# A GNN kernel's second layer: the order of VectorE's work, list slots and the self term

**Profile.** One profiled execution on the slowest core, in us unless ns is written; L12 is line 12 of the kernel. 1 busy time (PEld: TensorE's weight loads), 2 busy tenths in 40 slices (PEclk: granted clock), 3 DMA queues, 4 the chain that ended last, 5 costly groups with the idle time before them and its releaser, 6 DMA issues.

```text
span 6669.6 us, 179384 instructions
## 1 busy us (share of the span) xinstructions
PE 4624.0 (69%) x37698; PEld 3684.0 (55%) x37699; DVE 4169.7 (63%) x17839; ACT 3982.5 (60%) x9925; POOL 4768.8 (72%) x4793
## 2 busy tenths in 40 slices
PE   2555665665566565556556667779898989898997
PEld 1444554544445444445444455756666667666667
DVE  4745555554555555455555566677777777777776
ACT  0555665665566566556656666567666666666672
POOL 6577777777777777777777776177777767777772
PEclk9877777787778787777878777699999999999996
DMA  2222222222222222222222222211111111111111
GB/s 68 44 39 39 40 41 41 40 41 39 39 41 41 40 41 40 39 40 41 41 40 41 40 41 37 46 26 27 29 27 27 27 27 27 27 26 28 26 27 29
DMA packets 664699, 243.07 MB, mean 36 GB/s; under 512 B 572106, under 2 KB 587764, under 8 KB 664002
## 3 DMA queue, kind: packets, MB, share of 16 engines
q0 software_dynamic: 152112, 158.10, 12.4%
q1 hardware_dynamic: 511989, 78.71, 6.7%
HBM read 221.91 MB, written 14.53 MB: 35 GB/s over the span
## 4 chain that ended last, share of the span: by engine, by line
issue 31%; PE 28%; DVE 16%; ACT 12%; ACTq 7%; DVEq 5%; POOL 1%; another core or an unknown queue 1%; SPq 0%; DMA 0%; POOLq 0%
PE MP L1318 6%; DVE acc L1184 5%; ACT rank_rows_t L1601 5%; PE MP L1511 3%; ACT L L1612 3%; PE MP L1500 3%; DVE rank_rows_t L1206 3%; DVEq L1172 3%; PE EDP L1397 3%; ACTq L1612 3%; PE EDP L1494 2%; ACTq L1582 2%; PE MP L1316 2%; PE HB L1494 1%; ACT acc L1593 1%
## 5 line engine op out<-in xcount | busy, mean ns | idle before, releaser
L629 POOL DMA_INDIRECT arena<-in_x_dram,idxg x3125 | 3073.4, 983 | 1021.2 <-issue 969.0
L681 POOL DMA_INDIRECT arena<-x_by_node,pair x1589 | 1616.4, 1017 | 596.7 <-issue 476.9
L943 DVE SCALAR_TENSOR_TENSOR L<-iota,loT,EDP 128x128 f32<-128x128 f32 x3136 | 958.7, 342 | 710.2 <-PE EDP L1397 704.4
L1316 PE MATMUL MP<-zrow 1*99 1x512 bf16 x782 | 348.2, 445 | 1303.0 <-DVE U L966 841.9
L1500 PE MATMUL MP<-arena 128*128 128x192 bf16 x9457 | 1205.6, 248 | 0.3 <-ACT arena L1697 0.3
L1592 ACT ACTIVATE acc<-MP 99x511 f32 x782 | 466.6, 597 | 1185.1 <-PE MP L1318 1040.7
L1318 PE MATMUL MP<-U,L 128*99 128x128 f32 x6256 | 1040.1, 318 | 0.0
L1697 ACT ACTIVATE arena<-EDP 128x392 bf16<-128x392 f32 x1536 | 765.3, 499 | 380.8 <-PE EDP L1494 363.9
L1318 PEld LDWEIGHTS MP<-U,L 128*99 128x99 f32 x6256 | 850.5, 193 | 205.5 <-issue 205.5
L1500 PEld LDWEIGHTS MP<-arena 128*128 128x128 bf16 x9457 | 868.1, 99 | 167.4 <-issue 8.6
L1697 ACT ACTIVATE arena<-HB 128x392 bf16<-128x392 f32 x1536 | 742.1, 497 | 314.4 <-PE HB L1494 303.4
(11 more groups left out here) (285 smaller groups left out, 5872.7 us busy)
## 6 DMA issues: line engine op xcount, KB each, us to landing
arena<-in_x_dram,idxg POOLq DMA_INDIRECT x3125
L<-in_edge_attr_dram SPq DMA_DIRECT2D x781, 64.0 KB
arena<-x_by_node,pair POOLq DMA_INDIRECT x1589, 2.5
tile_lists<-lsb SPq DMA_DIRECT2D x25, 128.0 KB, 2.5
acc<-in_x_dram SPq DMA_DIRECT2D x1, 3104.0 KB
pair<-tile_lists SPq DMA_DIRECT2D x96, 32.0 KB
arena<-in_x_dram SPq DMA_DIRECT2D x13, 224.0 KB
x_by_node<-arena SPq DMA_DIRECT2D x13, 224.0 KB
```

Of the source, the lines that this page charges most:

```text
L629: g.indirect_dma_start(Gt[:, half * BT + k * GT + j, :], None, x[:, :], bass.IndirectOffsetOnAxis(ap=idxg[:, half, k * GT + j:k * GT + j + ...
L681: g.indirect_dma_start(ring[:, s % 2 * GT + j, :], None, x1_dram[:, :], bass.IndirectOffsetOnAxis(ap=lst_idx[:, s, 2 * GT + j:2 * GT + j + ...
L943: return v.scalar_tensor_tensor(out=selj[:, j, :], in0=iota[:, :], scalar=loT[:, bass.ds(q0 + j, 1)], in1=EDb[sl][:, j, :], op0=ALU.is_equ ...
```

**Starting point.**

- median of 3 runs: 6664.16 us (6661.47 to 6667.22)
- profiled execution, its own time: 6672.78 us
- its span: 6669.6 us
- granted TensorE clock, mean of the span: 0.831
- busy: PE, DVE, ACT, POOL: 69%, 63%, 60%, 72%
- gathers of the second layer (L681): 1589, 1616.4 us busy

**Task.**

```python
def _L1_gnn_ref(x, edge_index, edge_attr, msg_w, msg_b, self_w, self_b):
    msg_in = jnp.concatenate([x[src], edge_attr], axis=1)
    messages = msg_in @ msg_w + msg_b
    agg = jax.ops.segment_sum(messages, dst, num_segments=n)
    deg = jnp.maximum(jax.ops.segment_sum(ones, dst, num_segments=n), 1.0)[:, None]
    return x @ self_w + self_b + agg / deg
...
x = _layernorm(x + _L0_gnn_ref(x, ...), axis=-1)
x = _layernorm(x + _L1_gnn_ref(x, ...), axis=-1)
```

**Patch.** VectorE's work in an iteration is cut into 16 steps. In a step the additions stand between one-hots, where before they stood side by side; seven kept additions (of the tiles without a gather) and the first of the last gathered batch are done in the iteration, the other nine and the other three in the next one. The self term's input is turned one iteration ahead and its product is formed behind the kept sums. The lists have eight slots in place of four and lie in `L0`; nine buffers hold the high one-hots in place of eight.

```diff
-    NBUF = 8
+    NBUF = 9
...
-    SL = 4
+    SL = 8
...
-        lst = pair[:, :].bitcast(F32).rearrange("p (s k) -> p s k", s=SL)
-        lst_idx = pair[:, :].rearrange("p (s k) -> p s k", s=SL)
-        r0s = lsb[0:1, :, :].rearrange("o i k -> o (i k)")[:, 0:SL * 2 * GT].bitcast(I32)
+        lst = L0[:, 7 * P:7 * P + SL * 4 * GT].rearrange("p (s k) -> p s k", s=SL)
+        lst_idx = L0[:, 7 * P:7 * P + SL * 4 * GT].bitcast(I32).rearrange("p (s k) -> p s k", s=SL)
+        r0s = L0[0:1, 7 * P + SL * 4 * GT:7 * P + SL * 6 * GT].bitcast(I32)
...
             v.wait_ge(list_st, (NL + 1) * 16)
-            v.memset(r0s, 0).then_inc(second_set, 1)
...
+            v.wait_ge(agg, NB * BB)
+            v.memset(r0s, 0).then_inc(second_set, 1)
...
             def self_out(c):
+                v.wait_ge(y_p, c + 1)
                 v.tensor_tensor(xv[:, bass.ds(c, 1), :], YB.unsqueeze(1), xv[:, bass.ds(c, 1), :], ALU.add).then_inc(y_r, 1)
 
-            def count_onehots1(i, u, s):
+            def lo_onehot1(i, u, s):
 
                 v.wait_ge(counted, i * 32 + u + 1)
                 v.tensor_scalar(OHl[:, u, :], iotak[:, 0:P], lst[:, s, GT + u:GT + u + 1], None, ALU.is_equal)
+
+            def hi_onehots1(i, u, s):
+
                 k = u % NBUF
                 if u >= NBUF:
                     v.wait_ge(counted, i * 32 + u + 1 + GT - NBUF)
...
                                 iotak[:, :].rearrange("p (n k) -> p n k", n=2), lst[:, s, u:u + 1], None,
                                 ALU.is_equal).then_inc(oh_made, 1)
 
-            def rest_of1(i, s, u, r_b, r_k):
-
-                n = i * 32 + (0, 2, 3, 5, 6)[u]
-                if u % 2 == 0:
-                    add_batch1(3, u // 2 + 1, r_b[u // 2], n)
-                    n = n + 1
-                add_kept1(KEPT + u, r_k[u], n)
-
-            KEPT = 11
-            BUILDS = {1: 8, 3: 9, 4: 10, 6: 11, 7: 12, 9: 13, 10: 14, 12: 15, 17: 0, 19: 1, 21: 2, 23: 3, 25: 4, 27: 5, 29: 6, 31: 7}
+
+
+            KEPT = 7
+            BEGUN = QT - 1 + GT - KEPT
+            KEPT_AT = {11: (0,), 12: (1,), 13: (2,), 14: (3, 4), 15: (5, 6), 0: (7,), 1: (8,), 2: (9, 10), 3: (11,), 4: (12,),
+                       5: (13,), 6: (14, 15)}
+            MADE_AT = {0: (9,), 1: (10,), 2: (11,), 3: (12,), 4: (13,), 5: (14,), 6: (15,), 8: (0,), 9: (1,), 10: (2,), 11: (3,),
+                       12: (4,), 13: (5,), 14: (6,), 15: (7, 8)}
+
+            GATHERED_AT = [(1, 3, 1), (1, 3, 2), (1, 3, 3)] + [(0, q, j) for q in range(3) for j in range(QT)] + [(0, 3, 0)]
+
+            def step1(i, g, s, r_b, r_k, n, makes=True):
+
+
+                at, si = (i, s) if g < 8 else (i + 1, (s + 1) % SL)
+                kept = list(KEPT_AT.get(g, ()))
+                made = MADE_AT.get(g, ()) if makes else ()
+                if made:
+                    lo_onehot1(at, made[0], si)
+                if kept:
+                    t = kept.pop(0)
+                    add_kept1(t, r_k[t], n)
+                    n += 1
+                if made:
+                    hi_onehots1(at, made[0], si)
+                ago, q, j = GATHERED_AT[g]
+                if makes or ago:
+                    add_batch1(q, j, r_b[(ago, q, j)], n)
+                    n += 1
+                for u in made[1:]:
+                    lo_onehot1(at, u, si)
+                if g % 4 == 2 and makes:
+                    onehots1(i * QT + g // 4 + 1, s if g < 14 else (s + 1) % SL, (g // 4 + 1) % QT)
+                if kept:
+                    t = kept.pop(0)
+                    add_kept1(t, r_k[t], n)
+                    n += 1
+                for u in made[1:]:
+                    hi_onehots1(at, u, si)
+                return n
+
+            def ranks_begun1(before, before2):
+                r_b = dict(zip(GATHERED_AT, ranks1(before, GT + 3 * QT + 1, QT - 1)))
+                r_k = dict(zip(range(KEPT, GT), ranks1(before2, KEPT, GT - KEPT)))
+                return r_b, r_k
 
             def iteration1(i, next_loaded, s):
                 after, before, before2 = (s + 1) % SL, (s - 1) % SL, (s - 2) % SL
-                n = i * 32 + 8
-                for u in range(2 * GT):
-                    if u == 0:
-                        r3, rk = ranks1(before, GT + 3 * QT + 1, QT - 1), ranks1(before2, KEPT, GT - KEPT)
-                    if u < GT - KEPT:
-                        rest_of1(i, s, u, r3, rk)
-                    if u == 6:
-                        alone(v, acc_add, i * 32 + 8 + 2 * GT)
+                n = i * 32
+                r_b, r_k = ranks_begun1(before, before2)
+                for g in range(GT):
+                    ago, q, j = GATHERED_AT[g]
+                    if ago == 0 and j == 0:
+                        alone(v, agg1, i * QT + q + 1 + 2 * QT)
+                        r_b.update(zip(GATHERED_AT[g:], ranks1(s, GT + q * QT, QT if q < 3 else 1)))
+                    if g == 8:
+                        alone(v, list_in[after], next_loaded)
+                    if g == 11:
+                        r_k = dict(enumerate(ranks1(before, 0, KEPT)))
+                        alone(v, y_p, i + 1)
+                    n = step1(i, g, s, r_b, r_k, n)
+                    if g == 6:
+                        alone(v, acc_add, n + 2 * GT)
                         v.sem_inc(list_free, 1)
-                    for q, first in ((0, 6), (1, 14), (2, 22), (3, 30)):
-                        if u == first:
-                            alone(v, agg1, i * QT + q + 1 + 2 * QT)
-                            r = ranks1(s, GT + q * QT, QT if q < 3 else 1)
-                        if first <= u < first + 2 * QT and u % 2 == 0:
-                            add_batch1(q, (u - first) // 2, r[(u - first) // 2], n)
-                            n = n + 1
-                    if u == 15:
-                        self_in(i)
-                    if u == 17:
-                        alone(v, list_in[after], next_loaded)
-                    if u in BUILDS:
-                        count_onehots1(i if u < GT else i + 1, BUILDS[u], s if u < GT else after)
-                    if u in (4, 12, 20):
-                        onehots1(i * QT + u // 8 + 1, s, u // 8 + 1)
-                    if u == 20:
-                        rk = ranks1(before, 0, KEPT)
-                        alone(v, y_p, i + 1)
+                    if g == 12:
                         self_out(i)
-                    if u > 20:
-                        add_kept1(u - 21, rk[u - 21], n)
-                        n = n + 1
-                    if u == 28:
-                        onehots1((i + 1) * QT, after, 0)
+                    if g == 13:
+                        self_in(i + 1)
 
             v.wait_ge(list_in[0], 32)
             for u in range(NBUF):
-                count_onehots1(0, u, 0)
+                lo_onehot1(0, u, 0)
+                hi_onehots1(0, u, 0)
             onehots1(0, 0, 0)
+            self_in(0)
             with v.Fori(0, DI // UN) as k:
                 for s in range(UN):
                     iteration1(k * UN + s, k * (UN // SL * 32) + ((s + 1) // SL + 1) * 32, s % SL)
...
             def turn_sum1(i):
 
                 alone(t, sum_out, i + 2)
-                alone(t, list_free, i + 3)
+                alone(t, list_free, i + SL - 1)
                 for k in range(3):
                     mm = t.matmul(TB, Ssum[:, k * D:(k + 1) * D], ident[:, :], start=(k == 0), stop=(k == 2))
                 mm.then_inc(sum_t, 1)
...
             def self_out(c):
 
                 t.matmul(YB, xT[:, :], SW[:, :], start=True, stop=True).then_inc(y_p, 1)
+
+
+            B2_ADDED = 28
 
             def iteration1(i, arrived, s):
                 for u in range(2 * GT):
                     half, k = u // GT, u % GT
                     count1(i, u)
-                    if u == 12:
-                        alone(t, list_free, i + 3)
-                        self_in(i)
                     if u == GT + 3:
+                        turn_sum1(i)
                         alone(t, xT_r, i + 1)
-                        turn_sum1(i)
+                        self_in(i + 1)
                         self_out(i)
                     if k == 3:
                         t.wait_ge(evicted, i * 32 + half * GT + 4)
...
                     if k >= 3:
                         sum_half1(1 - half, HH * (k - 3) // (GT - 3), HH * (k - 2) // (GT - 3))
                     if u % 8 == 2:
-                        batch1(i, s, u // 8, QT, arrived, i * 32 + (27, 39, 44, 48)[u // 8])
-
+                        batch1(i, s, u // 8, QT, arrived, i * 32 + (B2_ADDED, 38, 47, 52)[u // 8])
+
+            self_in(0)
             with t.Fori(0, DI // UN) as k:
                 for s in range(UN):
                     iteration1(k * UN + s, k * (UN // 2 * 64) + (s // 2 + 1) * 64, s)
 
             t.wait_ge(evicted, DI * 32 + 4)
             sum_half1(1, 0, HH)
-            added = [DI * 32 + 27, DI * 32 + 40, DI * 32 + 40 + GT]
```

(33 more changed lines are left out.)

**Estimate beforehand.** GpSimd's gathers, 21.1 us an iteration, were taken as the bound; with stretching and imperfect meshing 21.5 us instead of about 22.5, so 96 us less over 96 iterations: 6568 us, range 6530 to 6645 us, faster 0.80.

**Effect.** The kernel needs nearly the same time, 0.26% less.

| | before | after |
|---|---|---|
| median | 6661.71 us (13 runs, 6651.89 to 6669.68) | 6641.81 us (13 runs, 6635.92 to 6650.51) |
| ratio to before, 95% interval | | 0.9974 (0.9966 to 0.9982) |
| span of the profiled execution | 6669.6 us | 6646.9 us |
| gathers of the second layer, busy | 1616.4 us | 1702.0 us |
| GpSimd's idle time ahead of them | 596.7 us | 484.1 us |

A forecast was written before the change was run, and what follows sets the result against it.

The forecast's parts named there:

- VectorE's order: Second layer's loop: waits between neighbouring additions and the self term's wait mostly go, about 2 us an iteration off VectorE.
- The wait for rank loads at the turn: VectorE's stall at the turn of an iteration, 2.1 us of 4.35 us idle before additions; rank loads stay and grow.
- the ninth buffer and the earlier one-hots: At the turn of an iteration, these cover most of the stall in which TensorE waits for one-hots; no separate size.
- the strongest way to a slower kernel: Additions between one-hot halves and longer rank loads starve TensorE: 0.4 us more an iteration, near 6700 us; slower 0.11.
- GpSimd as what remains: Once VectorE needs some 20 us an iteration, GpSimd's gathers remain: 1.32 us each with issue gap, 16 of them 21.1 us.
- The floor of 21.1 us an iteration: GpSimd's 16 gathers an iteration, on which nothing acts; at most 134 us gained over 96 iterations, 21.5 us an iteration taken.
- a denser VectorE: Under it GpSimd's gathers may stretch a little; with imperfect meshing of three engines, 21.5 us an iteration was taken.
- The end of the layer: What follows the second layer's 96 iterations; the prediction gave it no term, counting only the iterations' gain, 96 us.
- The list slots: Eight list slots take away GpSimd's wait for the list's transfer, most of its other idle time of 1.3 us an iteration.
- TensorE's clock: TensorE is busy 20.2 us of an iteration in the second layer's loop, part of it at a lower clock.

**Why the prediction was right in direction and wrong in size.**

**The main cause.** VectorE lost its waits as expected, and the pace passed to GpSimd, whose gathers then took longer: 1071 ns each for 1017. Of the 117.4 us of waiting that the change took away from GpSimd, 85.6 us came back as longer gathers. They stretch when they meet VectorE's `U` one-hot, an instruction of 0.67 us that reads two inputs from SBUF, and the growth is in one pattern: a high one-hot (128x784, 16-bit, one tensor input, about 0.41 us) running near the gather's start and `U` beginning within 0.7 us behind it. Over 1900 us such gathers held 23.1 us of stretch before and 122.0 us after, all others 77 and 56 us. With the `U` instruction split into four short ones with a single tensor input, the gathers fell to 981 ns and the changed kernel took 6611 us, 53.5 us below the kernel before instead of 19.9 us, even though the split costs VectorE time. The split in the kernel before cost 55 us.

**VectorE's order (right).** I expected the waits between neighbouring additions and the self term's wait to go, about 2 us an iteration. From 4500 to 6500 us the additions' idle time fell from 387.3 to 100.5 us, and the self term's from 66.5 to 0.8 us. The wait for rank loads at the turn went from the additions' rows and stands ahead of the one-hots now (104.5 us of "issue", up to 2.6 us at a time where it was 1.8). I also expected the ninth buffer and the earlier one-hots to cover most of it for TensorE: its edge-counting matmuls waited 179.1 us for high one-hots before and 21.0 us after. What I had named as the strongest way to a slower kernel, that additions between the halves of a one-hot starve TensorE, did not happen.

**GpSimd as what remains (right in the engine, wrong in the price).** I expected it to set the pace at about 1.32 us a gather. Its waits for anything but its own issue gap are 2.4 us over the whole layer, and from 5000 to 6000 us the gathers are 73.3% of the chain of waits with another 21.0% of issue time. But a gather with its gap took (1702.0 + 484.1) / 1589 = 1.38 us.

**The floor of 21.1 us an iteration (the step that failed).** I wrote that nothing acts on GpSimd's own time, took the gathers' mean from a kernel in which GpSimd was not the pace and allowed 0.4 us an iteration for stretching and imperfect meshing, 21.5 us in all. An iteration took 22.06 us (22.57 before). The gathers alone stretched by 85.6 / 1589 x 16 = 0.86 us. So the 96 iterations gave 48 us and not 96. I had named "a denser VectorE" as what might stretch the gathers. It isn't density: with an added one-input instruction of 667 ns VectorE was busy 79% of the time from 4500 to 6000 us (77% without it) and the gathers took 1014 ns, while an added two-input one of 673 ns, in the same place, drove them to 1127 ns. Of single gathers, all 20 that started less than 0.4 us after the two-input one had begun were stretched by over 0.75 us, and none of 53 that started so behind the one-input one was. What counts is how `U` and the high one-hots stand against a gather. After the change the same meetings recur in most iterations: 129 gathers started 0.3 to 0.4 us into a `U` one-hot (8 before), and 63 of 1378 took over 2 us (3 of 1359 before), 57 of them the third or fourth gather of an iteration. It is likely, and not shown by a run of its own, that they recur because TensorE and VectorE follow the arrival of GpSimd's batches once it sets the pace.

The Trainium skill has a rule on this in its page "SBUF — State Buffer", section "Who interferes with whom": a VectorE instruction with two SBUF inputs contends with a GpSimd instruction that reads SBUF. Its section "Summary: rules for kernel authors" adds that the second one to issue is blocked until the first has finished. These runs agree in part: the gather reads its row numbers from SBUF, and a gather that started while `U` ran was held until about the end of `U`. They differ in the order: in the 63 longest gathers `U` began 0.6 us behind the gather, and still the gather waited and not `U`; none of the 328 `U` one-hots that began while a gather ran took over 0.68 us. Here the measurement decides. The first of the two sections also says that a VectorE instruction with at most one SBUF input, outside the modes that use two ports, doesn't contend; the added one-input sum fits that. The high one-hots, with one tensor input, do hold gathers up (by 123 ns on average where they run across the start); in which mode they ran, no run here shows.

**The end of the layer (a term put at nothing).** I multiplied the gain of an iteration by 96 and put nothing for what comes behind the iterations. In the kernel before GpSimd was 29 us ahead when they ended, so that a part of its last gathers cost no time. Afterwards, as the pace, it was 3 us ahead, and from the 96th self term to the end it takes 171.0 us where it took 153.0: 18 us of the gain are lost there. The iteration before, 22.5 us by my count of self terms, was right (22.57).

**The list slots (not needed).** I wrote that eight slots take away GpSimd's wait for lists. With four slots the changed kernel has no such wait either (484.1 us idle, 481.7 us of it issue). With eight slots in the old order the wait for lists went too, but GpSimd waited for free buffers instead (72.1 us from 4500 to 6400 us), and the kernel took 6671.7 us beside 6664.7 us for the kernel before. So the slots alone give nothing, and with the new order the wait is gone without them. In the changed kernel four slots cost about 12 us, with 14.2 us more in the gathers; why the gathers differ isn't shown.

**TensorE's clock (named, with no gain forecast from it).** The granted clock of 5000 to 5500 us rose from 0.97 to 0.99, nearer to the upper of the two levels, 2.4 GHz. With GpSimd as the pace this bought little, as TensorE waited 126.5 us in 2000 us for gathered rows.

What stays open: why a gather with a high one-hot at its start and `U` 0.6 us in takes 2.1 us. In all 63 the gather ended 0.82 to 0.83 us after `U`, as gathers with `U` across their start did (0.82 us on average after the change). So it seems that the high one-hot holds the gather up first and `U` catches it before it has gone on; why it doesn't go on in the 0.1 us between the two, the traces don't show. It needn't be a high one-hot that comes first: with the added one-input sum four gathers started in its last 0.25 us, with `U` right behind it, and were stretched by 640 to 700 ns. No run moved `U` or the high one-hots within the step, so what their place alone is worth isn't known; nor did a run take the stretch away at no cost to VectorE.

**What to carry to other kernels.**

When a change takes the lead from one engine and gives it to another, price the new leader by its cost in its new company, not by its mean in the old kernel: 56 ns more on 1018 took back most of the waiting that was saved. Count what the new leader did ahead of the others before: work that it had done in advance (29 us here) comes back into the time at the end of the loop. Look in the timeline at the spread of a leader's instruction (0.94 us undisturbed, up to 2.1 us) and at what runs beside the long ones and just ahead of them. Before you lengthen or add a VectorE instruction beside GpSimd's indirect DMAs, ask how many of its inputs come from SBUF; a few short one-input instructions can be worth more than one long two-input one, but only where GpSimd is on the chain (-34 us here, +55 us where it wasn't).

**What the runs showed of the hardware.**

- An indirect DMA on GpSimd (128 rows of 64 f32 values) takes 0.94 us undisturbed and 0.30 us of gap. Where a VectorE comparison with two SBUF inputs (128x512 f32, 0.67 us) already runs at its start, it ends about 0.82 us after that instruction: it grew by 27 ns where the comparison began 0.5 to 0.6 us earlier, by 131 ns for 0.4 to 0.5 and by 513 ns for 0.1 to 0.2.
- In the kernel before the same comparison, beginning 0 to 0.7 us behind the gather's start, stretched none of 96 gathers by more than 8 ns where no high one-hot ran within 0.15 us of the start. Where one did, 133 of 173 grew by over 0.5 us after the change, up to 1.2 us.
- A 16-bit one-hot with one tensor input (128x784, 0.41 us) running across a gather's start stretched it by 110 to 123 ns on average. A sum over 128x512 f32 values with one SBUF input (0.67 us) stretched none of the 53 gathers that started less than 0.4 us after it had begun.
- VectorE's instructions are affected differently. `U` never took over 0.68 us after the change, though 328 of 344 began while a gather ran. Of the 1378 high one-hots (448 ns on average after, 424 ns before) 219 took over 0.5 us instead of about 0.41; each of these began while a gather ran, 164 of them 0.4 to 0.8 us into it.
